# A decoder's memory stage with another order of work on four engines

## What was changed

The order in which `period` issues stage 3's work is written anew on PE, ACT, DVE and POOL; each step keeps its operands. Four things beyond the order change. The weighted sum of the second attention moves one period earlier (tile i - 2 at the end of the period in place of i - 3 at the start of the next), the transpose of xn moves from the period after to the end of its own, and g_diag is made one period later. `csum4` gets two buffers. The waits are adapted, among them the mask product, which waits for rope of tile i - 1 in place of i - 2, and the projections, which wait for the decay logarithms of tile i in place of i + 1. SP's code is the same.

The core of the diff; lines of the new order on PE and DVE stand with the calls only:

```diff
 # buffers
+        csum4 = [sb(f"csum4{k}", [P, 4 * MH]) for k in range(2)]
...
 # PE, new end of a period
+                if live(i - 2):
+                    after(pe, a3.copied.of(i - 2), f_norm.of(i - 3, 1), f_v_copied.of(i - 2))
+                    weigh5(a3, 1, v_bd[u])
...
+                if live(i):
+                    after(pe, mixed.of(i), f_logits_copied.of(i - 4), f_v_copied.of(i - 1))
+                    pe.transpose(desk_ps[:, 0:P], xn[u], ident).then_inc(xn_turned.sem, 1)
...
 # PE, the mask product, moved behind the output projection
-                    after(pe, g_spread.of(i + 1), f_rotated.of(i - 2))
+                    after(pe, g_spread.of(i + 1), f_rotated.of(i - 1))
...
 # PE, projections
-                    after(pe, xn_copied.of(i - 1), m_shift.of(i + 1, 2), f_rotated.of(i - 2))
+                    after(pe, xn_copied.of(i - 1), m_shift.of(i, 2), f_rotated.of(i - 2))
...
 # ACT, new order of a period: h_T, exp 0, values copy, turned copy 0, o_T, square, m_vbd, x and c copies,
 #   x_T, exp 1, logits copy, turned copy 1, exp of the decay, floor, (softplus), turned memory copy
...
 # DVE, new start of a period
+                half4 = (j // 4) % 2
+                if live(i - 2):
+                    after(dve, a3.score.of(i - 2))
+                    shift5(a3, 1, i - 2, 0)
                 if live(i - 3):
                     divide5(a3, 1, i - 3)
                 if live(i):
+                    divide_mix(i, u)
...
+                if live(i):
+                    centre_heads(i, u)
+                if live(i - 1):
+                    after(dve, f_roped.of(i - 1), f_added.of(i - 3))
+                    rope5(f_rotated, 1 - u)
                 if live(i):
                     head_variance(i, u)
...
 # DVE, new end of a period
+                    apply5(f_norm, 2, 1 - u, x_out[1 - u], y[1 - u], f_rstd.of(i - 3), h_turned.of(i - 5),
+                           (xn_stored[1 - u], 16 * (i - 3 - (1 - u)) + 32))
...
                 if live(i):
                     apply5(mixed, 1, u, xn[u], x2_ring[j4], m_rstd.of(i, 4), xn_turned.of(i - 2))
-                if live(i - 3):
-                    apply5(f_norm, 2, 1 - u, x_out[1 - u], y[1 - u], f_rstd.of(i - 3), h_turned.of(i - 5),
-                           (xn_stored[1 - u], 16 * (i - 3 - (1 - u)) + 32))
...
 # POOL, g_diag, moved from the end (tile i + 2) to the second place (tile i + 1)
+                    after(pool, block_done.of(i + 1 + 3 - (j + 1) % 4), gm_ready.of(i - 1))
-                    after(pool, block_done.of(i + 2 + 3 - (j + 2) % 4), gm_ready.of(i))
...
 # POOL, the two powers of the memory's normalizations, moved behind f_rstd and r4 to the end of the period
+                    rstd5(m_rstd, 0, u)
+                    after(pool, mixed.of(i, 18))
+                    rstd5(m_rstd, 1, u)
```

More of the change, by code:

```diff
@@ L969, in period @@
                     values5(h_T[1 - u], f_w[:, 4, :], 0).then_inc(f_values.sem, 1)
+                if live(i - 2):
+                    turn5(a3, 1, i - 2, 0)
+                if live(i - 3):
+                    turn_ctx5(a3, 1, i - 3)
+                if j4 == 2 and live(i + 2):
+                    after(pe, block_done.of(i + 4), mixed.of(i, 5))
+                    pe.matmul(mix_ps[:, 0:4 * MH], const("tri2"), log_f4[:], start=True, stop=True).then_inc(csum_ready.sem, 4)
+                if live(i - 3):
+                    after(pe, f_o_copied.of(i - 3))
+                    pe.matmul(heads_of[1][:, 256:384], o_T[1], f_w[:, 5, :], start=True, stop=True, skip_group_check=True)\
+                      .then_inc(f_out.sem, 1)
+                if live(i + 1):
+                    after(pe, g_spread.of(i + 1), f_rotated.of(i - 1))
+                    pe.matmul(heads_ps[:], const("ones2"), g_diag[1 - u], start=True, stop=False)
+                    pe.matmul(heads_ps[:], ident16, causal16.unsqueeze(1).broadcast_to([P, MH, S]),
+                              start=False, stop=True).then_inc(gm_ready.sem, 1)
+                if live(i + 7):
+                    after(pe, mixed.of(i, 5), gated.of(i + 6), block_done.of(i + 5) if j4 == 2 else gated.of(i + 6),
+                          (in_loaded[1 - u], RING + 16 * (i + 7 - (1 - u)) + 32))
+                    pe.transpose(mix_ps[:, 0:P], x_in[1 - u], ident)
+                    pe.transpose(mix_ps[:, P:2 * P], c_in[1 - u], ident).then_inc(xc_turned.sem, 1)
+                if live(i - 4):
+                    after(pe, f_norm.of(i - 4), f_v_copied.of(i - 1), f_logits_copied.of(i - 5))
+                    pe.transpose(desk_ps[:, 0:P], x_out[u], ident).then_inc(h_turned.sem, 1)
                 if live(i + 7):
@@ L976, in period @@
                 if live(i - 4):
[L977 to L981, removed]
+                    after(pe, h_copied.of(i - 4))
+                    pe.matmul(desk_ps[:, 0:8], x_T[u], f_gate[:], start=True, stop=True, skip_group_check=True)\
+                      .then_inc(f_logits.sem, 1)
+                if live(i - 2):
+                    turn5(a3, 1, i - 2, 1)
+                if live(i - 1):
+                    after(pe, f_spread.of(i - 1), a3.copied.of(i - 2))
+                    scores5(a3, 1, q_ring[:, 1 - u, :], k_ring[2 + 1 - u], True)
                 if live(i + 1):
@@ L1272, in period @@
                 u, j4 = j % U, j % 4
-                if live(i):
-                    after(act, mixed.of(i, 7))
-                    act.activation(h_sq[u], h_mid[u], ACT.Square).then_inc(h_squared.sem, 1)
                 if live(i - 1):
```

140 lines of the change are left out of this document (56 added, 84 removed).

## What the kernel has to compute

```python
x = layernorm(x + attention_with_convolution(x))
x = layernorm(x + memory(x, ctx, ctx))        # mLSTM: 8 heads of 16
x = layernorm(x + ffn(x))                     # pre-norm attention with 16 heads of 8, then experts
...                                           # second layer

def memory(q, k, v):
    log_f = log_sigmoid(fg(q, k, v)); csum = cumsum(log_f)
    log_D = where(lower_triangle, csum_v - csum_m + ig, -inf)
    D = exp(log_D - max(log_D))
    C = (q @ k.T / 4 + q @ rpe[hops].T) * D
    h = C / (maximum(abs(sum(C)), exp(-max(log_D))) + 1e-6) @ v
    return head_norm(h) * (1 + w) + b
def ffn_attention(x):                         # first part of ffn
    q, k, v = rope(layernorm(x) @ Wqkv)
    return x + softmax(causal(q @ k.T / sqrt(8))) @ v @ Wproj
```

## The kernel as it stood

| | us |
|---|---|
| median of 3 runs | 4609.91 (4608.22 to 4623.54) |
| profiled execution | 4590.88 |
| its span | 4588.8 |
| stage 3 (windows, without its ends) | 921.2 to 2257.8 |
| busy over the span: PE, DVE, POOL, ACT | 3012.8, 2698.5, 1899.0, 1592.8 |
| mean granted clock of PE over the span | 0.779 |

### One profiled run, no edit

How to read it: one execution, slowest core, us unless ns; L and a number is a source line. 1 busy time by engine, 2 the same in 40 slices (tenths; PEclk the granted TensorE clock), 3 DMA queues, 4 the chain that set the end, 5 groups by cost and what they waited for, 6 DMA issues and landing times.

```text
span 4588.8 us, 91966 instructions
## 1 busy us (share of the span) xinstructions
PE 3012.8 (66%) x27246; PEld 2049.9 (45%) x27249; DVE 2698.5 (59%) x7148; ACT 1592.8 (35%) x3994; POOL 1899.0 (41%) x2306
## 2 busy tenths in 40 slices
PE   4999998567666666666602887888888881056610
PEld 2666664344444444444401565555655561045510
DVE  2777775366666666666510115888888885034445
ACT  2666664233333333333201333455555450011100
POOL 4222220144444444444365004555656552721157
PEclk9999998766776776676656997888888885578965
DMA  2111113411111111111012221001010100211123
GB/s 52 40 39 39 39 39 107 158 32 30 30 35 31 30 35 31 30 30 30 18 61 69 74 71 34 25 24 27 25 27 24 24 22 26 78 51 55 55 75 85
DMA packets 282376, 207.13 MB, mean 45 GB/s; under 512 B 61730, under 2 KB 246455, under 8 KB 281904
## 3 DMA queue, kind: packets, MB, share of 16 engines
q1 hardware_dynamic: 262960, 164.88, 12.2%
q0 software_dynamic: 19200, 39.62, 3.1%
HBM read 114.99 MB, written 90.18 MB: 45 GB/s over the span
## 4 chain that ended last, share of the span: by engine, by line
PE 18%; issue 14%; DVE 13%; POOL 3%; SPq 1%; DVEq 1%; DMA 0%; ACT 0%; another core or an unknown queue 0%; POOLq 0%; ACTq 0%
PE scores_ps L1035 3%; PE scores_ps L892 3%; DVE row_max L1551 2%; DVE z L1842 2%; POOL rows L2039 1%; PE scores_ps L901 1%; PE heads_ps L1084 1%; PE desk_ps L1042 1%; PE heads_ps L1042 1%; PE scores_ps L1145 1%; PE turned_ps L907 1%; POOL shared L2136 1%; DVE probs L1828 1%; DVE norm_stat L1529 1%; PE scores_ps L1147 1%
## 5 line engine op out<-in xcount | busy, mean ns | idle before, releaser
L1985 POOL TENSOR_TENSOR norm_rstd<-norm_veps,minus_half 128x1 f32<-128x1 f32 x384 | 243.9, 635 | 467.2 <-DVE norm_veps L1533 467.0
L901 PE MATMUL scores_ps<-consts,probs 128*128 128x128 f32 x1536 | 302.2, 340 | 144.6 <-ACT probs L1256 143.9
L901 PEld LDWEIGHTS scores_ps<-consts,probs 128*128 128x128 f32 x1536 | 221.6, 174 | 234.7 <-ACT probs L1256 230.4
L2039 POOL DMA_INDIRECT rows<-e_in,slot_put x256 | 249.0, 973 | 164.0 <-issue 107.4
L1256 ACT ACTIVATE probs<-probs 128x512 f32<-128x512 f32 x384 | 241.7, 629 | 178.3 <-DVE probs L1553 166.2
L1260 ACT ACTIVATE turned<-scores_ps 128x512 f32<-128x512 f32 x384 | 225.0, 594 | 71.0 <-PE scores_ps L901 55.9
L1470 DVE TENSOR_REDUCE row_max<-scores_ps 128x8 f32<-128x512 f32 x256 | 175.0, 683 | 62.9 <-PE scores_ps L755 58.1
L1188 ACT ACTIVATE probs<-probs 128x512 f32<-128x512 f32 x256 | 161.3, 630 | 136.4 <-DVE probs L1472 133.9
L985 PE MATMUL scores_ps<-consts,probs 128*128 128x128 f32 x256 | 71.1, 433 | 184.4 <-DVE probs L1648 184.4
L1894 DVE COPY shared<-turned_ps 128x256 f32<-128x256 f32 x72 | 30.6, 425 | 264.8 <-issue 168.4
L1553 DVE TENSOR_TENSOR probs<-scores_ps,row_max 128x512 f32<-128x512 f32 x256 | 177.1, 692 | 8.9
(11 more groups left out here) (338 smaller groups left out, 9019.0 us busy)
## 6 DMA issues: line engine op xcount, KB each, us to landing
hop_dram<-shared SPq DMA_DIRECT2D x64, 256.0 KB, 2.1
hop_in<-hop_dram SPq DMA_DIRECT2D x64, 256.0 KB
rows<-zero_rows SPq DMA_DIRECT2D x64, 144.0 KB
shared<-rows SPq DMA_DIRECT2D x72, 128.0 KB
moe<-shared SPq DMA_DIRECT2D x72, 128.0 KB, 1.9
rows<-zero_rows SPq DMA_DIRECT2D x64, 128.0 KB
c_in<-in_ctx SPq DMA_DIRECT2D x128, 64.0 KB
c_two<-in_ctx SPq DMA_DIRECT2D x128, 64.0 KB
```

What stands on the lines that cost most here:

```text
L901: last = pe.transpose(scores_ps[:, a, g, P * k:P * k + P], probs[a][:, P * hp:P * hp + P], ident)
L1985: pool.tensor_tensor(n_rstd[:, k, u, :], n_veps[:, k, u, :], minus_half[:, 0:1], ALU.pow).then_inc(sig.sem, 1)
L2039: pool.indirect_dma_start(out=rows, out_offset=bass.IndirectOffsetOnAxis(ap=slot_put[:, c, U * n + i:U * n + i + 1], axis=0), in_=put_rows ...
```

## On the chip

The edit saved 6.7% of the run time.

| | before | after |
|---|---|---|
| median of 4 runs each, us | 4615.23 (4608.22 to 4623.54) | 4306.82 (4303.25 to 4309.58) |
| profiled execution and its span, us | 4590.88, 4588.8 | 4309.58, 4307.5 |
| mean granted clock over the span | 0.779 | 0.811 |

After is faster: ratio 0.9331 [0.9311, 0.9351], 308 us by the medians. The forecast was 4315 us.

The account below looks back on a forecast made before the run. No engine was full; PE and DVE took turns, 21.2 us a period, at clock 0.69. DVE's busy time, gaps and waits summed to 16.5 us: 4.7 x 63 = 296 us less, 4315 us, range 4250 to 4446.

Parts of the forecast that it names:

- squares' wait: DVE's head variance waits for ACT's square, queued behind other ACT work: 0 to 1.8 us a period, 0.9 taken.
- z product, x_out, change: Two DVE instructions freed of POOL's shared path: 575 to 291 ns and 666 to 347 ns, 0.28 and 0.32 us gained.
- xn, change: DVE's xn normalization waits out POOL's 512-column key spread of 1037 ns: 1.02 us lost a period, bounds 0 and 1.04.
- xn's power, r_tmp's power: DVE's waits for POOL powers: 0.4 us before xn, behind the second statistics; 0.47 before the first normalization, unchanged.
- the turns of PE and DVE: DVE's waits for PE, 3.05 us before rope and 1.67 at the denominator each period, would both go.
- z and the shared path: DVE's 1914 ns z addition would no longer meet POOL's 1895 ns spread: 1.6 us gained a period, bounds 0 to 1.6.
- the sign "below 1 us": DVE's idle time before the head variance, waiting for ACT's square, would be below 1 us.
- the first rival: PE stays behind at the lower clock; memory multiply waits 1.2 us, squares 1.8; 18.6 us a period, 4446 us; chance 0.22.
- the path from xn's end to rope, "2.7 us": Transpose 0.33, ScalarE copy 0.46, projections at most 1.91: 2.7 us, covered by 3.8 us of DVE work before rope.
- they are merely queued behind both halves' transposes: PE's projections need none of the exponentials PE idles for; only the issue order makes them late.
- The forecast of 0.8 or more: Granted clock in stage 3 would rise from 0.69 to 0.8 or more, with PE's gaps under 1 us.
- The slow rival: Clock falls for good: PE at 1.2 GHz bounds the kernel, 21.9 us a period, 44 us more, 4654 us; chance 0.05.

Follow-up runs that it names:

- the one move that was tried: Kernel before, with POOL's 1024-column key spread waiting until after the z addition: ratio 0.9902 to the kernel before, 45 us faster.
- both edits: Changed kernel with ACT's square directly behind the first half's exponential and POOL's 512-column key spread waiting for xn: 4207.99 us, ratio 0.9126 to the kernel before.

## Afterwards

### Why the prediction was right, and where not

**The sum.** Predicted 16.5 us a period, measured 16.44; the gain over 63 periods was 305 us, with 296 predicted. Term by term it was less exact than that, and the errors cancelled:

| us a period | predicted | measured |
|---|---|---|
| rope's wait | 0 | 0.29 |
| denominator's wait | 0 | 0.01 |
| squares' wait | 0.9 | 1.30 (80.8 / 62) |
| z addition, change | -1.62 | -1.62 |
| z product, x_out, change | -0.28, -0.32 | -0.22, -0.31 |
| xn, change | +1.02 | +0.69 against r_tmp's 346 ns |
| xn's power, r_tmp's power | 0.4, 0.47 | 0.28, 0.40 |
| DVE busy | 13.14 | 12.93 (814.53 / 63) |
| gaps and the loop's jump | 1.3, 0.3 | 1.23 together (the rest to 16.44) |

**Right: the turns of PE and DVE.** The two waits of DVE for PE, 4.7 us a period, shrank to 0.3; the projections put back cost 92 us.

**Right: z and the shared path.** It was counted at its full length, and putting the spread back beside it cost 121 us, 97 of them on that line. In the old order the one move that was tried did not give the same relief: the multiply took the blow. In the new order the spread runs beside instructions of DVE that read PSUM:

```profile
1514.35 1.90 POOL L1995 TENSOR_TENSOR shared<-rope_k,consts 128x1024 f32<-128x1024 f32 x1
1515.58 0.69 DVE L1613 TENSOR_TENSOR decay<-heads_ps,row_max 128x512 f32<-128x512 f32 x1
```

The Trainium skill (GPSIMD Engine Reference, 8. Key points) says that POOL contends with DVE's instructions that have two SBUF inputs or run in a two-port mode. The rows agree: z addition and multiply, with two inputs from SBUF, are hit, at 1829 and 1762 ns, while the decay subtraction above, with one from PSUM, takes its usual 0.69 us beside the spread. xn is hit too, at 1036 ns, with one tensor from SBUF; in which mode it ran, no run shows.

**Mis-sized: the squares' wait.** The step took 0.9, "the middle, as the clock was mixed", between 1.8 at the lower level and 0 at the upper. It is 1.30, and 0.44 with the clock raised (27.9 / 63). The mechanism held and so did both bounds: 1.83 us in the 27 periods at the lower level, 0.27 in the 17 at the upper. The middle was the wrong choice, since in 46 of 63 periods the clock was at the lower level for all or part of this stretch, which the stage's mean of 0.81 doesn't tell; the sign "below 1 us" failed with it. That is part of the first rival's mechanism, but its other half, a wait of 1.2 us before the memory multiply, didn't come (3.4 us in the whole stage).

**Failed: the path from xn's end to rope, "2.7 us".** From xn's end (1505.67) to the end of the projections (1509.59) it took 3.9 in the period shown, and 3.5 in the mean. The step added the transpose, ScalarE's copy and the projections. It mixed prices of the two clock levels, and left out the memory scores, which stand between the transpose and the projections: h_T was there at 1507.02, PE was busy until the projections began at 1507.51. In the 36 periods whose clock over this chain was below 0.6 it took 4.0 us, 0.8 of it for the memory scores once h_T was there, against 3.4 that DVE has in front of rope (3.8 were counted), and rope waited 0.44 us. In the 17 above 0.9 it took 2.2 us with the memory scores in it, and rope never waited. Together 0.29 us of the wait stayed.

**Mis-sized: xn.** Which of the two wins the path was called rightly (POOL). The blocked instruction was priced as its own length plus POOL's, about 1.37 us, and takes 1.04, since it ends 0.09 us after POOL does. The prediction's own rows showed that already: x_out, which started 0.09 us after a g_diag of 1.08 us, took 1.07, a loss of 0.72 us and not of 1.02.

**Half wrong: "they are merely queued behind both halves' transposes".** Moved alone, the projections gained 73 us and stood waiting for their buffer, which DVE's decay logarithms still held. The change loosened both ties at once: it also moved the mask product behind the projections. The mask product alone was not moved in any run.

**Too little said: the clock.** The forecast of 0.8 or more held barely (0.81, and 0.79 in the second profile of the same kernel), but apart from the choice of the squares' middle the text used the clock as a condition and gave it no term. That PE's idle stretches would stay below 1 us failed at the wait for xn (up to 2.2 us) and at the loop's jump. Spare products alone gave 99 us in the old order and 62 in the new. How much of the change's 305 us comes through the clock is not separated: the order and the clock changed together. The slow rival was far off; seven of PE's eighteen blocks are still transposes. The Trainium skill (TensorE: Matmul & The Clock Gate, Part 4: PE-mode transpose) says that the upper level doesn't engage for transposes, as they don't count as busy in the same way. A stage at 0.81, and at 0.87 with both edits and as many transposes, shows that this did not decide here. No run tested transposes against products.

### What to carry to other kernels

Where two engines take turns, look for every tie, the shared buffer as well as the written order: one loosened alone gives only part of the gain. A wait behind PE is priced at both clock levels and weighed by how many periods find that stretch at each, not by the stage's mean, and a few spare products show in one run whether the clock costs time. A large instruction of POOL is moved to where DVE reads from PSUM, not merely away from the one it hits now.

### What was not expected

More work on PE made both kernels faster (0.9785 [0.9763, 0.9807] of before with twelve spare products a period; 0.9197 against 0.9332 with six in the new order), while in the order with both edits six spare products left stage 3 as long as it was (939.1 against 937.7 us). The untouched fifth stage took between 960.6 and 1010 us in different profiles; what sets it wasn't tried.
